# Sums of squares of q and k by four 32-column products side by side, with six buffers of squares

**Trace summary.** How to read it: one execution, slowest core, us unless ns; L and a number is a source line. 1 busy time by engine, 2 the same in 40 slices (tenths; PEclk the granted TensorE clock), 3 DMA queues, 4 the chain that set the end, 5 groups by cost and what they waited for, 6 DMA issues and landing times. The chain is left out here.

```text
span 2363.1 us, 34385 instructions
## 1 busy us (share of the span) xinstructions
PE 2308.4 (98%) x12556; PEld 1422.8 (60%) x12578; DVE 1772.9 (75%) x1825; ACT 1294.3 (55%) x1633; POOL 249.8 (11%) x275
## 2 busy tenths in 40 slices
PE   8999979999999999999999999989999999999997
PEld 7888844444444444444444444378888888888886
DVE  7777748998889988899898998955556555565554
ACT  4444458888888888888888888711111111111121
POOL 2111112110021100211002110000000000000001
PEclk9999989999999999999999999989999999999999
DMA  7767795100921008210082101441111021110100
GB/s 253 253 237 252 230 262 104 33 23 6 181 54 33 24 6 170 60 33 24 6 162 69 33 24 40 144 155 36 36 36 54 19 72 36 37 54 18 36 19 18
DMA packets 126292, 197.42 MB, mean 84 GB/s; under 512 B 14488, under 2 KB 39576, under 8 KB 126112
## 3 DMA queue, kind: packets, MB, share of 16 engines
q1 hardware_dynamic: 126128, 195.25, 29.6%
HBM read 122.83 MB, written 72.37 MB: 83 GB/s over the span
## 5 line engine op out<-in xcount | busy, mean ns | idle before, releaser
L1041 ACT ACTIVATE probs<-score 128x1024 f32<-128x1024 f32 (+3 forms) x1152 | 1000.1, 969 | 176.2 <-PE score L953 175.3
L1104 DVE TENSOR_TENSOR total<-total,probs 128x2048 f32<-128x2048 f32 (+3 forms) x468 | 982.9, 2100 | 79.3 <-POOL probs L915 22.2
L953 PE MATMUL score<-queries,keys 98*128 98x512 f32 (+3 forms) x2304 | 641.8, 406 | 12.0 <-ACTq L1025 6.2
L953 PEld LDWEIGHTS score<-queries,keys 98*128 98x128 f32 x2304 | 380.7, 189 | 434.4 <-ACT probs L1041 350.0
L1444 ACT ACTIVATE hidden<-slot,gate_scale_sb 128x512 f32<-128x512 f32 x128 | 88.3, 690 | 633.8 <-PE slot L1374 633.8
L969 PE MATMUL ctx_acc<-probs,values 128*32 128x512 f32 (+3 forms) x3584 | 421.5, 561 | 0.0
L1513 DVE SCALAR_TENSOR_TENSOR hidden<-slot,up_scale_sb,hidden 128x512 f32<-128x512 f32 x128 | 96.1, 751 | 255.1 <-ACT hidden L1444 254.9
L915 POOL TENSOR_SCALAR_AFFINE_SELECT probs<-probs 128x512 f32<-128x512 f32 x128 | 168.3, 1316 | 1007.3 <-ACT probs L1041 1007.3
L1374 PE MATMUL slot<-xt_hi,w_front 128*128 128x512 f32 x608 | 238.3, 392 | 1.5 <-DVE xt_lo L1554 1.5
L1374 PE MATMUL slot<-xt_lo,w_front 128*128 128x512 f32 x608 | 238.0, 391 | 0.0
L969 PEld LDWEIGHTS ctx_acc<-probs,values 128*32 128x32 f32 x3584 | 85.4, 108 | 194.0 <-issue 149.0
(11 more groups left out here) (135 smaller groups left out, 2202.1 us busy)
## 6 DMA issues: line engine op xcount, KB each, us to landing
keys<-k_hi SPq DMA_DIRECT2D x64, 256.0 KB
queries<-q_hi SPq DMA_DIRECT2D x64, 256.0 KB
wq_int<-in_wq SPq DMA_DIRECT2D x48, 256.0 KB, 3.3
wq_float<-wq_f SPq DMA_DIRECT2D x48, 256.0 KB, 2.8
x_raw<-in_x_t SPq DMA_DIRECT2D x32, 256.0 KB, 3.7
v_rows<-v_out SPq DMA_DIRECT2D x32, 256.0 KB, 2.3
q_hi<-part_hi SPq DMA_DIRECT2D x32, 256.0 KB, 2.5
q_lo<-part_lo SPq DMA_DIRECT2D x32, 256.0 KB, 2.8
```

The costliest lines, as they stand in the source:

```text
L953: ins = pe.matmul(score[u % RING][:, i, cut(t):], keys[0:ROWS, kb // ST, h, kb % ST * P:(kb % ST + 1) * P], queries[0:ROWS, q_buffer[ch], ...
L1041: act.activation(probs[:, t % PB, 2 * p:2 * p + 2, cut(t):], score[u % RING][:, :, cut(t):], ACT.Exp).then_inc(exped, 1)
L1104: dve.tensor_tensor(into, into, now, ALU.add).then_inc(added, 1)
```

**Starting point.**

| | before |
|---|---|
| time, median of 3 | 2367.89 us |
| profiled execution, own time / span | 2364.88 us / 2363.1 us |
| TensorE matmul busy (PE) | 2308.4 us (98%) |
| TensorE weight load busy (PEld) | 1422.8 us (60%) |
| VectorE busy (DVE) | 1772.9 us (75%) |
| ScalarE busy (ACT) | 1294.3 us (55%) |
| mean granted clock of TensorE | 0.99 |

**Task.**

```python
qkv = einsum('bsd,de->bse', x, Wqkv)                  # x: 1 x 4096 x 512
q, k, v = split(qkv, 3)
q = layernorm_scale_only(q, q_ln_scale)               # over 512, eps 1e-6
k = layernorm_scale_only(k, k_ln_scale)
scores = einsum('bshd,bthd->bhst', q / sqrt(32), k)   # 16 heads, causal
attn = softmax(where(causal, -inf, scores))
x = layernorm(x + einsum('bhst,bthd->bshd', attn, v) @ out_W)
x = layernorm(x + down(silu(gate(x)) * up(x)))        # int weights, inner width 2048
```

**Change tried.** The four jobs of q (and of k) are now summed together: four products, each with `select` of 32 columns (before, 128 columns, all but four of them zero), write rows 0-31, 32-63, 64-95 and 96-127 of the bank `norms`, each with start and stop of its own. The group is due once its fourth square is made, and stands behind the transposes of the next job (or behind the next unit without one). `squares` has six buffers in place of two and lies over `zeros` and `one_fill`; ScalarE therefore waits for the stores of these two before its first square.

```diff
-        squares = sb("squares", [P, 2, CH], BF16)
-        select = sb("select", [P, DC, P], BF16)
+        select = sb("select", [P, HD], BF16)
...
+        fill_at = (nc.sbuf_base + 31) // 32 * 32
         zeros = sb("zeros", [P, 2 * HEADS * S // P // 4])
         one_fill = sb("one_fill", [2 * HG, CH])
+        sb("squares_end", [P, (SQUARES * CH // 2 - 3 * CH // 2)])
+        squares = at("squares", [P, SQUARES, CH], fill_at, BF16)
...
             def norm(o, i):
-                pe.wait_ge(sq_ready, NJ * o + i + 1)
-                if i % DC == 0:
-                    pe.wait_ge(norms_read, 2 * o + i // DC + 1)
-                g = i % DC
-                pe.matmul(norms[i // DC][:], select[:, g, :], squares[:, i % 2, :],
-                          start=g == 0, stop=g == DC - 1).then_inc(norms_done, 1)
+                pe.wait_ge(sq_ready, NJ * o + DC * i + DC)
+                pe.wait_ge(norms_read, 2 * o + i + 1)
+                for g in range(DC):
+                    own = slice(g * HD, (g + 1) * HD)
+                    ins = pe.matmul(norms[i][own, :], select[:], squares[:, (DC * i + g) % SQUARES, :], start=True, stop=True)
+                ins.then_inc(norms_done, 1)
...
                         job(o, par if own else 1 - par, i)
-                        if len(due) > 1:
+                        if due:
                             norm(*due.pop(0))
-                        due.append((o, i))
+                        if i % DC == DC - 1:
+                            due.append((o, i // DC))
...
             act.wait_ge(scales_ready, 2)
+            act.wait_ge(zero_stored, 80)
...
             def high(o, i):
-                act.wait_ge(norms_done, NJ * o + i + 1)
+                act.wait_ge(norms_done, 2 * o + 2 + (i >= SQUARES))
                 g = i % DC
-                act.activation(squares[:, i % 2, :], b[:], ACT.Square, scale=mix_root[:, g:g + 1]).then_inc(sq_ready, 1)
+                act.activation(squares[:, i % SQUARES, :], b[:], ACT.Square, scale=mix_root[:, g:g + 1]).then_inc(sq_ready, 1)
...
-            for g in range(DC):
-                for h in range(HG):
-                    ins = dve.memset(select[h * HD:(h + 1) * HD, g, g * HD + h:g * HD + h + 1], 1.0)
+            for h in range(HG):
+                ins = dve.memset(select[h * HD:(h + 1) * HD, h:h + 1], 1.0)
...
             def top(o, i):
-                dve.wait_ge(norms_done, NJ * o + DC * (i + 1) + 2)
+                dve.wait_ge(norms_done, 2 * o + i + 1 + 2)
```

More of the change, by code:

```diff
@@ L164, in project @@
     ACCS = 4
+    SQUARES = 6
     NU, NJ = 3 * ST, 2 * DC
```

**Effect.** Change in run time: -0.25%.

The changed kernel takes 2362.23 us (median of 15 runs, 2358.74 to 2365.55), against 2367.42 us for the kernel before beside it (15 runs): 5.2 us less by the medians. The ratio is 0.9975 with a 95% interval of [0.9969, 0.9982], a gain of 0.18 to 0.31%. The prediction was 2360 us, a gain of 8 us.

What follows compares the result with a forecast made beforehand. The prediction took TensorE to bound the projection: sixteen groups would fall from about 14.4 to 6.4 us, 8 us less, giving 2360 us, with a range of 2355.5 to 2365.

Steps and rivals of the forecast that it cites:

- TensorE bounds the projection, and time taken off it shortens the run one for one: Projection stage: TensorE is busy all of a steady 50 us, so time taken off it should shorten the run equally.
- Before, a sum of squares costs 0.22 us and a group 0.9 us: Projection before the change: one 512-column product costs about 0.22 us, a group of four 0.9, sixteen groups about 14.4 us.
- After, a group costs 0.4 us (0.3 to 0.55): Projection after the change: four strip products likeliest cost 0.4 us a group, so sixteen groups cost 6.4 us, 8 us less.
- the stage's tail: End of the projection: the last group comes there, where other waits rule, and may give nothing.
- No new wait of TensorE on the last square of q: Projection: q's group runs one unit (about three us) behind its last square, which follows its transposes within about 1.5 us.
- The strongest way to a slower kernel: Projection strips: no overlap, draining at width changes; four products still cost 0.9 us, plus some 0.2 a group; about 2371 us.

**Why the prediction was right in its mechanism and too high in its gain.**

The main cause of the measured 5.2 us is that four 32-column products on four separate strips stream in about the time of one full-width product: four more of them cost TensorE only 0.22 us, as one 128-column product does. A group of four fell by that from 0.89 to 0.53 us. Put back at full width, with the grouping and the six buffers kept, the four cost 0.89 us again and the kernel took 2365.81 us, against 2366.32 for the kernel before beside it. Four 32-column products that all stood on one strip cost 1.17 us. So it is the separate strips, not the narrowness, the grouping or the buffers.

By the steps of the prediction:

- *TensorE bounds the projection, and time taken off it shortens the run one for one.* This held in the steady chunks. One went from 38.31 to 37.56 us, with TensorE busy all of 200 to 250 us in both kernels. Six such chunks make 4.5 us; the medians differ by 5.2, with an interval of 4.3 to 7.3. The other kernels agree as well (six chunks against before, then medians): with the group at full width 0.2 to 0.5 us less and 0.5 measured; with the strip products issued twice 1.7 and 1.7; with one full-width product in place of each group 7.9 and 7.9.
- *Before, a sum of squares costs 0.22 us and a group 0.9 us.* This held: the full-width group took 0.89 us.
- *After, a group costs 0.4 us (0.3 to 0.55), from the attention's 32-column products at 0.108 us each and at most 0.1 us for changing width.* This is the term that was mis-sized: a group costs 0.53 us, near the upper end. The two parts were off in opposite directions, so that the sum came near is partly luck. The products themselves were cheaper than the attention's, which are fp32 where these are bf16: 0.22 us for four instead of 0.43. A weight load didn't set their pace, as the prediction had supposed: one is shown 92 to 94 ns long, yet a further product cost 0.055 us. The fixed price of standing between full-width products was 0.30 us instead of 0.1 or less. It shows in three places: the strips start 0.08 us late, about 0.11 us pass beyond the streaming of one product before the next full-width one starts, and the product behind that one is 0.11 us late. Sixteen groups at 0.89 - 0.53 = 0.36 us would save 5.8 us, not 8. The twelve in the steady chunks save 4.3 by this price, where the chunks gave 4.5. The prediction set one group aside for the stage's tail; four stand in the last chunk.
- *No new wait of TensorE on the last square of q.* This held in the steady chunks and missed in the last one: there a new wait of 0.5 us for the squares of q appeared, and the one for k was 1.5 us where it had been 1.4.
- *The strongest way to a slower kernel: strips don't overlap, and each change of width drains the array.* Half of it was there. A fixed price of the changes was real and, at 0.30 us a group, even above the 0.2 us that this way gave it, but the overlap was nearly complete, and so the kernel became faster.

The fixed price could have been read before the change, in the attention. There eight strip products stand between full-width ones (kernel before, timelines of the same stretch):

```profile
800.64 0.40 PE L953 MATMUL score<-queries,keys 98*128 98x512 f32 x1
800.97 1.06 PE L969 MATMUL ctx_acc<-probs,values 128*32 128x512 f32 x8
801.96 0.72 PE L953 MATMUL score<-queries,keys 98*128 98x512 f32 x2
802.52 1.02 PE L953 MATMUL score<-queries,keys 98*128 98x512 f32 x3
```

From 800.64 to 802.52 are 1.88 us, for three full-width steps of 0.23 us (the score product ahead of 800.64 starts at 800.41) and eight strip products of 0.108. That leaves about 0.33 us. The lengths of 1.06 and 1.92 us for eight and sixteen strip products, from which the prediction worked, do not hold it.

The waits of TensorE up to 345 us, kernel after, are behind the point on the squares of q:

```profile
PE turn L428 <- DVE normed_qk L594: 2.4, 1, 2.4
PE norms_k L437 <- ACT squares L502: 1.5, 1, 1.5
...
PE norms_q L437 <- ACT squares L502: 0.5, 1, 0.5
```

The Trainium skill, "TensorEngine Tiling (Array Packing)", Key Properties, states that changing the tiling mode drains TensorE, and that different tiles run loads and products in parallel. The traces fit both: 0.30 us fixed per group, and four products shown 0.40 us long together. Whether the array is drained or the weights of the next full-width product are loaded late, no run here tells apart. The Trainium skill, "TensorE: Matmul & The Clock Gate", The mechanism and Measured speedup vs the span model, puts each further tile at about 4 ns; by an estimate from that, four are about 12 ns longer than one, and here they are 0.40 us against 0.38 or 0.39, which agrees. In a group of only four the change of width decides: from 0.89 to 0.53 us is 1.7 times, not 4.

The last chunk is another matter. In the two profiled executions the lead of the changed kernel was 4.4 us at its start (277.82 against 273.39 us), 2.9 us at the transposes of the check (327.32 against 324.46) and 2.6 us at the first scores (334.07 against 331.43). On the way it had risen to 5.0 us (298.49 against 293.54). A first 1.1 us went in a longer wait for VectorE's `normed_qk`, 2.4 us in the row above and 1.1 before. Then TensorE's clock fell: its granted clock from 300 to 320 us is 1.00 before and 0.84 after.

```profile
300.00:320.00 20.00, 14.28 (x74) 11.07 (x74) 8.27 (x12) 11.16 (x19) 0.48 (x1) 1.00 1.04 355
300.00:320.00 20.00, 15.86 (x73) 11.93 (x72) 5.90 (x9) 11.63 (x20) 0.00 (x0) 0.84 1.04 368
...
312.94 0.80 PE L428 MATMUL turn<-ident,normed_qk 128*128 128x128 f32 x4 [1.01 <-ACT part_hi L503]
...
314.39 0.63 PE L406 MATMUL acc<-w_hi,x_lo 128*128 128x512 f32 x1
314.81 0.63 PE L406 MATMUL acc<-w_hi,x_hi 128*128 128x512 f32 x1
```

The first row is the kernel before, the others are the kernel after. From 313.96 to 316.52 us the full-width products start 0.43 us apart instead of 0.23, at a granted clock of 0.50 (1.2 GHz). The lead was 4.0 us ahead of this stretch (316.94 against 312.94) and 2.6 us behind it (320.38 against 317.77). A shorter such stretch at 301 us was made up by shorter waits behind it. The profiles with the group at full width, with the strips twice and with one full-width product per group each show such a fall in their last chunk too. There TensorE waits 1.7 to 3.8 us for `normed_qk`. So in these single executions a lead that reaches the last chunk is partly lost again, by a longer wait for VectorE and by the slower clock behind the waits. With one full-width product per group the lead was 8.0, 6.0 and 2.3 us at the three places; its last 3.7 us went ahead of the first scores, where TensorE stood 9.9 us against 6.1 to 6.8 in the other four, for a cause that stays open. Whether the losses are the rule stays open too: the medians over many runs are not below what the six steady chunks give, and no run here took the last chunk by itself.

**What to carry to other kernels.**

Products with few output columns are worth placing side by side on separate strips: here four cost the streaming of one. The price is paid at the edges, about 0.3 us per stay among full-width products, more than one full-width product of 512 columns costs (0.22 us). So gather as many strip products as possible into one stay: four saved 0.36 us, while the next four would cost 0.22 instead of 0.88. When a row of another stage is taken as a model for a new instruction, read from the starts of its neighbours what it costs to get into that form and out again, which the length of the row hides; and see that the data type is the same. And count how many units of work stand in the steady part: here twelve groups of sixteen.

**What the runs showed of the hardware.**

- A 32-column bf16 product of 512 columns of squares costs 0.22 us on TensorE when it follows another on the same strip, as a 128-column one does; on four strips it is 0.22 us for all four.
- The fixed price of strips between full-width products was the same with four products (0.53 - 0.22 = 0.31 us), with eight (0.74 - 0.44 = 0.30) and with four on one strip (1.17 - 0.88 = 0.29).
- The weight load of 32 bf16 columns is shown 92 to 94 ns long, hardly shorter than 98 ns for 128 columns, but four on four strips were busy 0.10 us together.
- The fp32 context products of the attention, also on four strips, cost 0.43 us for four (eight are shown 1.06 us long and sixteen 1.92), twice the bf16 ones here. What sets their pace was not tried. Their stay of eight between full-width score products had a fixed price of about 0.33 us.
- In the last chunk of the projection, behind waits of 0.5 to 2.4 us, the granted clock of TensorE fell to 0.50, and full-width products of 512 columns started 0.43 us apart instead of 0.23. In the kernel before, waits of 1.1 to 1.8 us in that stretch left it at 1.00 up to 320 us.
